# Third layer norm: the channel mean is taken out of the output weights and the bias ahead of time

## What was changed

Once the output weights `wo2` of the self attention are loaded, VectorE computes the mean of each of their rows over the output channels and takes it off, and does the same with the bias `bo`; this stands between the `reduce_piece` calls 11 and 19. GpSimd splits the centred `wo2`. The second residual is built from the already centred first one (`x1c`), so the sum that VectorE forms at the third norm is centred as it comes: one `tensor_tensor` replaces `add_and_sum` and `centre`. The mean itself is wanted by the last addition only. It is put together from the first residual's mean, the bias's mean and a product of the attention's output with the column of (negated) weight means, four fp32 matmuls of one column in the place of `keep_clock(4)`. `keep_clock(5)` ahead of the turn becomes `keep_clock(3)`.

```diff
--- before.py
+++ after.py
@@ -163,6 +163,7 @@
         lsum, lexp, nlam = sb("lsum", [P, 2]), sb("lexp", [P, 2]), sb("nlam", [P, 1])
         sq, ssq, rms = sb("sq", [P, NH, HD]), sb("ssq", [P, NH]), sb("rms", [P, NH])
         x2 = sb("x2", [P, C])
+        wo2_mean, bo_mean, x2_mean = sb("wo2_mean", [P, KC]), sb("bo_mean", [P, 1]), sb("x2_mean", [P, 1])
         x2T_hi, x2T_lo = x1T_hi, x1T_lo
         x1c = x2c = h2
         lg, rk, rk2 = sb("lg", [P, E]), sb("rk", [P, E, E]), sb("rk2", [P, E, E])
@@ -201,6 +202,7 @@
         srec_ready, qscale_ready = sem("softmax_scale_ready"), sem("query_scale_ready")
         half_rstd_ready = sem("half_rstd_ready")
         w_split = sem("late_weights_split")
+        wo2_centred, x2_mean_done, x2_mean_kept = sem("wo2_centred"), sem("x2_mean_projected"), sem("x2_mean_kept")
         oT_rest, x1T_rest = sem("oT_rest_kept"), sem("x1T_rest_kept")
         lam_in, lam_exp = sem("lambda_in"), sem("lambda_exp")
         dve_part, s_done = sem("score_part"), sem("scores_done")
@@ -505,6 +507,7 @@
             for p in range(4, PAIRS):
                 const_rows(p)
             split(2, "wqkv", wqkv_s, wqkv_hi[:], wqkv_lo[:])
+            pool.wait_ge(wo2_centred, 2)
             split(3, "wo2", wo2_s, wo2_hi[:], wo2_lo[:])
 
             def gate_up_lo(e, parts=range(KC)):
@@ -845,11 +848,15 @@
             pe.wait_ge(w_split, 3)
             pe.wait_ge(oT_kept, 3)
             project_split(ps[:, 2, 0:C], oT_hi, oT_lo, wo2_hi, wo2_lo, slice(0, C), (oT_rest, 3)).then_inc(wo_done, 1)
-            keep_clock(5)
+            keep_clock(3)
 
             pe.wait_ge(xn_ready, 3)
             turn(3, x2c).then_inc(xT_ready, 1)
-            keep_clock(4)
+            for n, part in enumerate((oT_hi, oT_lo)):
+                for kc in range(KC):
+                    last = nc.tensor.matmul(ps[:, 5, 0:1], part[:, kc, :].bitcast(F32), wo2_mean[:, kc:kc + 1],
+                                            start=(n == 0 and kc == 0), stop=(n == 1 and kc == KC - 1))
+            last.then_inc(x2_mean_done, 1)
             pe.wait_ge(xT_kept, 3)
 
             def logits():
@@ -862,6 +869,8 @@
 
             def gate_up(e):
                 pe.wait_ge(gu_lo_done, KC * (e + 1))
+                if e == 1:
+                    pe.wait_ge(x2_mean_kept, 1)
                 if e >= 2:
                     pe.wait_ge(h_done, e - 1)
                 for half in range(2):
@@ -1034,6 +1043,19 @@
                         nc.vector.tensor_tensor_reduce(out=junk[:, n * D2:(n + 1) * D2], in0=lam_s[:, 2 * n, :],
                                                        in1=lam_s[:, 2 * n + 1, :], scale=1.0, scalar=0.0, op0=ALU.mult,
                                                        op1=ALU.add, accum_out=lsum[:, n:n + 1]).then_inc(lam_in, 1)
+                if a == 11:
+                    dve.wait_ge(ld["wo2"], 16)
+                    link(nc.vector.tensor_reduce(wo2_mean[:], wo2_s[:], AX.X, ALU.add))
+                    link(nc.vector.tensor_scalar(wo2_mean[:], wo2_mean[:], -1.0 / C, None, ALU.mult))
+                if a in (13, 15):
+                    kc = (a - 13) // 2
+                    nc.vector.tensor_scalar(wo2_s[:, kc, :], wo2_s[:, kc, :], wo2_mean[:, kc:kc + 1], None,
+                                            ALU.add).then_inc(wo2_centred, 1)
+                if a == 17:
+                    link(nc.vector.tensor_reduce(bo_mean[:], bo_s[:], AX.X, ALU.add))
+                    link(nc.vector.tensor_scalar(bo_mean[:], bo_mean[:], 1.0 / C, None, ALU.mult))
+                if a == 19:
+                    link(nc.vector.tensor_scalar(bo_s[:], bo_s[:], bo_mean[:, 0:1], None, ALU.subtract))
                 if a == 23:
                     dve.wait_ge(weighed, CHUNKS // 2)
                     nc.vector.tensor_copy(acc_s[:, 0:4, :], ps[:, 6, :].rearrange("p (c t) -> p c t", c=4)).then_inc(acc_kept, 1)
@@ -1060,9 +1082,11 @@
                 nc.vector.tensor_tensor(lo[:], ps[:, bank, 0:C].rearrange("p (c t) -> p c t", c=KC),
                                         hi[:].bitcast(F32), ALU.subtract).then_inc(done, 1)
 
-            nc.vector.tensor_tensor(x1b[:], x1, bo_s[:], ALU.add).then_inc(vchain, 1)
+            nc.vector.tensor_tensor(x1b[:], x1c[:], bo_s[:], ALU.add).then_inc(vchain, 1)
             chain[0] += 1
             rest(x1T_lo, x1T_hi, 3, xT_kept, 2, x1T_rest)
+            nc.vector.scalar_tensor_tensor(x2_mean[:], xsum[:, 0:1], 1.0 / C, bo_mean[:], ALU.mult, ALU.add).then_inc(vchain, 1)
+            chain[0] += 1
             dve.wait_ge(rstd_ready, 2)
             nc.vector.tensor_scalar(qscale[:], rstd[:, 1:2], rstd[:, 1:2], D2 ** -0.5, ALU.mult,
                                     ALU.mult).then_inc(qscale_ready, 1)
@@ -1161,11 +1185,13 @@
                                            ALU.mult).then_inc(o_ready, 1)
             rest(oT_lo, oT_hi, 1, oT_kept, 3, oT_rest)
             dve.wait_ge(wo_done, 2)
-            add_and_sum(x2[:], ps[:, 2, 0:C], x1b[:], 1)
-            centre(x2c[:], x2[:], 1).then_inc(xn_ready, 1)
+            dve.wait_ge(vchain, chain[0])
+            nc.vector.tensor_tensor(x2c[:], ps[:, 2, 0:C], x1b[:], ALU.add).then_inc(xn_ready, 1)
             dve.wait_ge(xn_ready, 3)
             mean_square(x2c[:], 1)
             rest(x2T_lo, x2T_hi, 3, xT_kept, 3, x2T_rest)
+            dve.wait_ge(x2_mean_done, 1)
+            nc.vector.tensor_tensor(x2_mean[:], x2_mean[:], ps[:, 5, 0:1], ALU.subtract).then_inc(x2_mean_kept, 1)
             dve.wait_ge(rstd_ready, 3)
             nc.vector.tensor_scalar(half_rstd[:], rstd[:, 2:3], 0.5, None, ALU.mult).then_inc(half_rstd_ready, 1)
             link(nc.vector.tensor_scalar(half_var[:], rstd[:, 2:3], rstd[:, 2:3], 0.5, ALU.mult, ALU.mult))
@@ -1203,8 +1229,10 @@
                 if e + 1 < E:
                     hidden(e + 1)
                 hidden_lo(e)
+            dve.wait_ge(x2_mean_kept, 1)
             dve.wait_ge(y_done, E)
-            nc.vector.tensor_tensor(x2[:], x2[:], ps[:, 0, 0:C], ALU.add).then_inc(out_ready, 1)
+            nc.vector.scalar_tensor_tensor(x2[:], x2c[:], x2_mean[:, 0:1], ps[:, 0, 0:C], ALU.add,
+                                           ALU.add).then_inc(out_ready, 1)
 
 
 def _turned(w, rows=slice(None)):
```

## The program it belongs to

```python
x = x + _L0_xattn_ref(_layernorm(x), ctx_2048, mask, ...)
x = x + _L0_attn_ref(_layernorm(x), Wq, Wk, Wv, Wo, bo, ...)   # ends with: return out @ Wo.T + bo
x = x + _L0_ffn_ref(_layernorm(x), gate_weight, gate_up_proj, down_proj)

def _layernorm(x, eps=1e-05):
    m = jnp.mean(x, axis=-1, keepdims=True)
    v = jnp.var(x, axis=-1, keepdims=True)
    return (x - m) / jnp.sqrt(v + eps)
```

## Baseline

| What | Value |
|---|---|
| Median of 3 runs (lowest, highest) | 164.87 us (164.46, 165.25) |
| The profiled execution's own time | 164.72 us |
| Its span in the profile | 162.9 us |
| TensorE matmul (PE) busy | 156.2 us, 96% |
| VectorE (DVE) busy | 108.7 us, 67% |
| ScalarE (ACT) busy | 88.5 us, 54% |
| GpSimd (POOL) busy | 114.7 us, 70% |
| Share of the chain that ended last | PE 75%, DVE 9%, queue of SyncE 6%, DMA 6% |

### Its profile

One profiled execution on the slowest core, in us unless ns is written; L12 is line 12 of the kernel. 1 busy time (PEld: TensorE's weight loads), 2 busy tenths in 40 slices (PEclk: granted clock), 3 DMA queues, 4 the chain that ended last, 5 costly groups with the idle time before them and its releaser, 6 DMA issues.

```text
span 162.9 us, 3370 instructions
## 1 busy us (share of the span) xinstructions
PE 156.2 (96%) x1344; PEld 130.9 (80%) x1344; DVE 108.7 (67%) x187; ACT 88.5 (54%) x158; POOL 114.7 (70%) x77
## 2 busy tenths in 40 slices
PE   7999999998999999999999999979999999999993
PEld 7886899985888888888897763668898788888883
DVE  0699897867987688978324689798355844334552
ACT  3494454355676868677895165150242599433340
POOL 1036999959995029999997599979910099999800
PEclk9999999999999999999999999999999999999999
DMA  4993089999998299305129300000480983000000
GB/s 151 302 371 143 4 177 205 305 214 219 225 231 203 56 416 422 151 0 193 68 36 344 141 6 0 0 0 0 149 370 0 321 292 162 4 0 0 0 0 32
DMA packets 6451, 24.10 MB, mean 148 GB/s; under 512 B 1314, under 2 KB 1826, under 8 KB 4644
## 3 DMA queue, kind: packets, MB, share of 16 engines
q1 hardware_dynamic: 6148, 23.37, 46.9%
q10 hardware_dynamic: 288, 0.52, 1.1%
HBM read 17.47 MB, written 0.13 MB: 108 GB/s over the span
## 4 chain that ended last, share of the span: by engine, by line
PE 75%; DVE 9%; SPq 6%; DMA 6%; ACT 1%; issue 1%; POOL 0%; DVEq 0%; POOLq 0%
PE ps L639 13%; PE ps L691 11%; PE ps L705 10%; PE ps L664 7%; PE ps L895 7%; PE ps L645 6%; PE ps L586 6%; DMA kstack_a<-k_lo 6%; PE ps L811 6%; SPq L260 4%; PE ps L831 3%; PE ps L879 2%; SPq L238 2%; PE ps L631 1%; PE ps L741 1%
## 5 line engine op out<-in xcount | busy, mean ns | idle before, releaser
L1000 DVE TENSOR_REDUCE part_max<-ps 128x1 f32<-128x1024 f32 x32 | 37.9, 1219 | 9.6 <-PE ps L664 9.6
L363 ACT ACTIVATE probs<-ps 128x512 f32<-128x512 f32 x64 | 35.2, 598 | 11.8 <-PE ps L691 11.5
L514 POOL TENSOR_TENSOR gate_up_lo<-gate_up,gate_up_hi 128x1024 fp32r<-128x1024 f32 x16 | 37.9, 2389 | 1.2 <-ACT gate_up_hi L373 0.9
L519 POOL TENSOR_TENSOR down_lo<-down,down_hi 128x1024 fp32r<-128x1024 f32 x8 | 19.0, 2395 | 9.4 <-ACT down_hi L379 9.4
L705 PE MATMUL ps<-probs,vals 128*32 128x128 f32 x512 | 17.3, 276 | 0.0
L1192 DVE SCALAR_TENSOR_TENSOR th<-th,ps 128x512 f32<-128x512 f32 x8 | 5.5, 689 | 14.9 <-ACT th L429 14.9
L705 PEld LDWEIGHTS ps<-probs,vals 128*32 128x32 f32 x512 | 13.0, 110 | 2.1
L525 POOL CAST gate_up_hi<-gate_up 128x1024 fp32r<-128x1024 f32 x8 | 8.1, 1044 | 8.9 <-DMA gate_up<-in_wgu 8.9
L645 PEld LDWEIGHTS ps<-cs 128*128 128x128 f32 x96 | 11.6, 193 | 1.0 <-issue 1.0
L429 ACT ACTIVATE th<-ps,half_rstd 128x512 f32<-128x512 f32 x8 | 5.5, 687 | 12.6 <-PE ps L639 12.5
L645 PE MATMUL ps<-cs 128*128 128x128 f32 x96 | 12.0, 275 | 0.0
(11 more groups left out here) (192 smaller groups left out, 349.0 us busy)
## 6 DMA issues: line engine op xcount, KB each, us to landing
gate_up<-in_wgu SPq DMA_DIRECT2D x8, 1024.0 KB, 6.0
down<-in_wdn SPq DMA_DIRECT2D x8, 512.0 KB, 4.4
kstack_a<-k_hi SPq DMA_DIRECT2D x8, 256.0 KB, 5.0
kstack_b<-k_hi SPq DMA_DIRECT2D x8, 256.0 KB, 5.6
ctx_raw<-in_ctxT SPq DMA_DIRECT2D x3, 512.0 KB, 6.8
kstack_a<-k_lo SPq DMA_DIRECT2D x4, 256.0 KB, 7.1
kstack_b<-k_lo SPq DMA_DIRECT2D x4, 256.0 KB, 8.3
wqkv_s<-in_wqkv SPq DMA_DIRECT2D x1, 768.0 KB, 9.7
```

What stands on the lines that cost most here:

```text
L363: nc.scalar.activation(probs[g % PT][:], ps[:, score_bank(g), :], ACT.Exp).then_inc(expd, 1)
L514: nc.gpsimd.tensor_tensor(gu_lo[e][:, kc, :], gu_w[e][:, kc, :], gu_hi[e][:, kc, :].bitcast(F32), ALU.subtract).then_inc(gu_lo_done, 1)
L519: nc.gpsimd.tensor_tensor(dn_lo[e][:], dn_w[e][:], dn_hi[e][:].bitcast(F32), ALU.subtract).then_inc(dn_lo_done, 1)
L1000: nc.vector.tensor_reduce(part_max[:, a:a + 1], ps[:, 2 * (a % 2):2 * (a % 2) + 2, :], AX.XY, ALU.max).then_inc(piece_max, 1)
```

## Forecast, written ahead of the run

Where the change acts, a chain of single steps (projection, VectorE's addition, sum and centring, TensorE's turn) was taken to bound the kernel. 164.87 us less 0.4 for the third norm, other terms absorbed, gave 164.5 us, range 163.9 to 165.2.

## Timing with the edit

The kernel now needs 1.4% more time.

| What | Before | After |
|---|---|---|
| Median (lowest, highest) | 164.91 us (164.46, 165.25) | 167.45 us (166.2, 167.84) |
| Ratio to before, 95% interval | | 1.0138 [1.0109, 1.0167] |
| Span of the profiled execution | 162.9 us | 166.0 us |

The kernel became 1.4% slower, where 0.2% faster was forecast. (The median of before is of four runs here; the 164.87 us above is of three of them.) The first page lines of the profile after show where to look: VectorE (DVE) is busy for 114.9 us in place of 108.7, TensorE hardly longer.

The account below looks back on a forecast made before the run.

Parts of the forecast that it names:

- The shortening of the third norm: Third norm: one plain addition releases the turn 0.42 to 0.47 us sooner; 0.4 us taken off.
- The mean's matmuls in the place of filling ones: Behind the turn: four one-column matmuls (eight passes) replace eight filling passes, 0.81 against 0.89 us; neither gain nor loss.
- The last addition: Final addition: reads one operand more, which costs at most 0.05 us.
- The price of the added VectorE work: Chunk stage: sum and short scaling some 0.85 us after piece 11, later additions 0.4 to 0.65 us each.
- Its next step: Chunk stage: VectorE falls 0.4 us behind once; two PSUM places and the following rounds' waits should take that up.
- The rival that was named: Chunk stage: all added VectorE work, about 2.8 us, delays TensorE in full, 167.2 us; slower by over 0.5%: 0.11.
- GpSimd's later start with the output weights: GpSimd: splits the weights some 4 us later, ahead of a long wait for expert weights.

## Review

### Why the prediction was wrong

The main cause, shown by the runs: two added VectorE instructions could not run beside GpSimd and waited until its running instruction had ended. So the scaling of the two weight means took 1.85 us and the subtraction from the bias 2.54 us. VectorE then delivered the piece maxima late, TensorE waited, and two rounds became 1.78 and 1.39 us longer. With the same instructions moved to moments in which GpSimd waits they took 0.16 and 0.35 us, and the kernel took 164.67 us (ratio 0.999 [0.9968, 1.0011]) in place of 167.45. With only GpSimd's order changed it took 164.71 us. TensorE's clock is not the cause: three of the changed kernel's four executions (166.2, 167.2 and 167.84 us) had a mean granted clock of 1.0, the fourth (167.7 us) of 0.988.

**The shortening of the third norm: right.** The forecast worked out 0.42 to 0.47 us less between the addition and the turn, and took 0.4 off. From the addition to the first expert matmul it went from 2.03 to 1.57 us. The mean's matmuls in the place of filling ones cost nothing: 0.79 us for eight passes against 0.89. The last addition, priced at up to 0.05 us more, took 0.48 us in place of 0.42. In the profiled executions some 0.3 us of this reaches the end: from the last weighing matmuls to the end of the span it is 77.77 to 77.92 us in the four kernels that have the new third norm, and 78.10 to 78.18 in the three that have the old one. The times of whole executions do not resolve it: with the two instructions moved the kernel took 164.67 us, with GpSimd's order changed 164.71, and 164.89 with the scaling done one element at a time and the bias mean taken off within a later addition. All three intervals hold 1. The forecast of -0.4 us (ratio 0.9976) is just outside the interval of the last and inside those of the other two.

**The price of the added VectorE work: the step that failed.** The scaling was priced at about 0.2 us and the later additions at 0.4 to 0.65 us, from their size; the sum over 512 elements was priced like a reduction of 0.60 us on the chain. As work this was right: 0.16, 0.34 and 0.35 us where GpSimd stands still, and 0.68 us for the sum. The reduction that served as a model even ran beside a GpSimd instruction, and so did the sum: this form is not held. The scaling and the subtraction have another form (`tensor_scalar`), and theirs is. The forecast asked which of VectorE's waits the new instructions fit into; it did not ask what GpSimd does at that time, nor which forms can run beside it. Its next step, that the two PSUM places and VectorE's later waits take up what VectorE falls behind, reckoned with 0.4 us; in the place of that stood delays of 1.85 and 2.54 us, and the two places did not cover them. The trace before had GpSimd's side on view: it was computing `wqkv_lo`, a remainder of split weights, from 45.61 to 49.09 us, where the scaling was to stand.

**The sign was there in the trace before.** The product of two lambda vectors, eight elements per partition, took 0.79 us at its first call and 0.15 at its second, in the timeline of the kernel before:

```profile
43.22 0.79 DVE L1034 CUSTOM_DVE_ANT_0 junk<-lam_s 128x8 f32<-128x8 f32 x1
...
43.94 0.15 DVE L1034 CUSTOM_DVE_ANT_0 junk<-lam_s 128x8 f32<-128x8 f32 x1
```

GpSimd in the same timeline:

```profile
35.48 8.52 POOL L470 TENSOR_SCALAR kstack_b<-mask_u,cs 2x2048 fp32r<-2x2048 uint8 x4 [1.91 <-PE ps L586]
45.61 3.48 POOL L499 TENSOR_TENSOR wqkv_lo<-wqkv_s,wqkv_hi 128x1536 fp32r<-128x1536 f32 x1
```

The first call ended at 44.01 us, and GpSimd's last row of constants at 44.00. In the kernel after the same first call took 1.62 us and ended at 44.65, GpSimd's at 44.63. A `tensor_scalar` of 256 elements, as the additions were to be, stood there too:

```profile
39.30 0.54 DVE L1030 TENSOR_SCALAR gate<-gate 128x256 f32<-128x256 f32 x1
```

It took 0.54 us, where the added ones take 0.34 beside an idle GpSimd, and ended at 39.84, 0.15 us behind the second of those four rows of constants (39.69). No run has it alone, so its hold is inferred. An instruction that is much longer than its twin, and that ends with an instruction of another engine, is to be suspected of having been held.

**The rival that was named had the right time by luck.** The forecast priced the other side at 167.2 us, with all the added VectorE work, about 2.8 us, delaying TensorE in full. All that work is still there in the kernel with the two instructions moved (164.67 us), and it costs nothing that can be measured. So that the changed kernel's 167.45 us lies near 167.2 is chance; the delay came from the waiting, not from the work.

**GpSimd's later start with the output weights: right in effect.** The forecast was some 4 us later, ahead of a long wait for the expert weights. GpSimd split them at 55.53 us in place of 49.15, 6.4 us later, and then still waited 1.94 us for the expert weights; with the two instructions moved it was 4.1 us later (53.23).

What makes the spread of the changed kernel's runs, 166.2 to 167.84 us, stays open. That the length of the holds differs from run to run would fit, but only one execution was profiled.

### What to carry to other kernels

Before an instruction is put into a gap of VectorE, look up what GpSimd runs at that moment: a VectorE instruction that cannot run beside it waits, as it did here, for what is left of GpSimd's instruction, whatever its own size. Held time is shown as the busy time of the held instruction, so compare its length with that of an equal one elsewhere and its end with the ends on GpSimd. Three repairs worked here: move the instruction to a time at which GpSimd waits, give it a form that is not held, or change GpSimd's order.

### What the runs showed of the hardware

A VectorE `tensor_scalar` from SBUF to SBUF on 2 or 256 elements per partition did not proceed while a GpSimd `tensor_tensor` ran: 1.85 and 2.57 us on 2 elements, 2.54 and 1.23 on 256, with ends 0.02 us (2 elements) and 0.15 to 0.16 us (256) behind GpSimd's. On one element per partition it was not held: 0.33 and 0.34 us for two of them, and 0.21 for the row maxima. `tensor_reduce` from SBUF was not held either, 0.68 us both beside a GpSimd instruction and without one. The Trainium skill, "SBUF — State Buffer", section "Who interferes with whom", has it so: VectorE and GpSimd share a port pair that is locked for a whole instruction, `tensor_scalar` can take it when its operands allow a mode with two ports, and `tensor_reduce` never contends. The traces agree: 1.85 us against 0.16 for the one, 0.68 in either case for the other.

The same section says that VectorE instructions with two SBUF inputs contend with a GpSimd instruction that reads SBUF. The lambda product has two SBUF inputs and was held beside GpSimd's constant rows, which read the mask from SBUF (0.79 and 1.62 us against 0.15), so this agrees as well. The wait can also fall on GpSimd. With the change, the addition that makes `x1b` takes both operands from SBUF, and GpSimd's one-element instruction that started 0.18 us into it took 0.29 us in place of 0.19 and ended 0.05 us behind it. The stage lost no time by that.

TensorE's waits can cost twice. In the kernel before with one held VectorE instruction added, TensorE waited 0.81 and 0.40 us in one round, and its granted clock was then 0.50 (1.2 GHz) from 53.5 to 55.4 us. Two of that kernel's four executions had a mean clock of 0.990 and took 168.26 and 167.92 us, two of 0.999 and took 166.38 and 166.62. The changed kernel's profiled execution had waits of the same length and kept a clock of 1.00, so these runs do not settle when it falls.
